# Queries and keys of the self-attention: stacked by transfers from tile to tile instead of through DRAM

### Which function is being tuned?

```python
def _L0_attn_ref(x, w_qkv, w_o):        # 32 heads of 16, 8 key/value heads
    qkv = x @ w_qkv
    ...
    xq = _apply_rope(xq)                # (b, 32, 128, 16)
    xk = _apply_rope(xk)                # (b, 8, 128, 16)
    keys = jnp.repeat(xk, 4, axis=1)
    values = jnp.repeat(xv, 4, axis=1)
    scores = jnp.einsum('bhsd,bhtd->bhst', xq, keys) * 0.25
    scores = jnp.where(causal, scores, -jnp.inf)
    probs = jax.nn.softmax(scores, axis=-1)
    out = jnp.einsum('bhst,bhtd->bhsd', probs, values)
    ...
    return out @ w_o

x = _layernorm(x + self_attention(x))
x = _layernorm(x + cross_attention(x, ctx))
x = _layernorm(x + feed_forward(x))
```

### Which lines change?

Each part of `qk_h` and `qk_l` is sent straight into its places in `qS` and `bd`: 8 transfers of 128 KB for the queries (half, repeat, part) and 8 of 64 KB for the keys. A transfer fills 16 partitions of the stacked tile. The spills, their semaphores and the scratch arrays are gone. ScalarE and VectorE now wait with the next batch's rounding until the stacks of the batch before have landed, where they waited for its spills. At the start, the 8 transfers of the first keys are issued after the spill of value tile 6 and ahead of that of tile 7.

```diff
-            def q_spill(n, l):
+            def q_stack(n, l):
                 if l:
                     sp.wait_ge(qk_l_ready, 2 * n + 1)
                 else:
                     sp.wait_ge(qk_h_ready, 2 * n + 1)
-                    if n > 0:
-                        sp.wait_ge(q_stacked, 64 * n)
+                    if n >= 2:
+                        sp.wait_ge(scores_ready, 8 * (n - 1))
                 for hp in range(2):
-                    sp.dma_start(q_d[hp, l], (qk_l if l else qk_h)[64 * hp:64 * hp + 64, 0:4, :]
-                                 .rearrange("p j t -> p (j t)").bitcast(F32)).then_inc(q_spilled, 16)
+                    for r in range(2):
+                        at = 64 * hp + 32 * r + 16 * l
+                        sp.dma_start(qS[n % 2][at:at + 16, :, :].rearrange("d (a j) t -> d a (j t)", a=4).bitcast(F32),
+                                     (qk_l if l else qk_h)[64 * hp:64 * hp + 64, 0:4, :]
+                                     .rearrange("p j t -> p (j t)").bitcast(F32)).then_inc(q_stacked, 16)
-            def k_spill(n, l):
+            def k_stack(n, l):
...
-                for r in range(2):
-                    sp.dma_start(k_d[l, r], (qk_l if l else qk_h)[:, 4, :].bitcast(F32)).then_inc(k_spilled, 16)
-            def q_stack(n):
-                sp.wait_ge(q_spilled, 64 * (n + 1))
-                if n >= 2:
-                    sp.wait_ge(scores_ready, 8 * (n - 1))
-                for hp in range(2):
-                    for r in range(2):
-                        at = 64 * hp + 32 * r
-                        sp.dma_start(qS[n % 2][at:at + 32, :, :].rearrange("p s t -> p (s t)").bitcast(F32),
-                                     q_d[hp].rearrange("l (d a) x -> (l d) (a x)", a=4)).then_inc(q_stacked, 16)
-            def k_stack(n):
-                sp.wait_ge(k_spilled, 64 * (n + 1))
-                if n < 2:
-                    sp.wait_ge(bd_cleared, n + 1)
-                else:
-                    sp.wait_ge(scores_ready, 8 * (n - 1))
+                    if n < 2:
+                        sp.wait_ge(bd_cleared, n + 1)
+                    else:
+                        sp.wait_ge(scores_ready, 8 * (n - 1))
                 for hp in range(2):
-                    sp.dma_start(bd[n % 2][64 * hp:64 * hp + 64, :, hp, :].bitcast(F32),
-                                 k_d.rearrange("l r (d g) t -> (l r d) g t", g=NG)).then_inc(k_stacked, 16)
+                    for r in range(2):
+                        at = 64 * hp + 32 * l + 16 * r
+                        sp.dma_start(bd[n % 2][at:at + 16, :, hp, :].bitcast(F32),
+                                     (qk_l if l else qk_h)[:, 4, :].bitcast(F32)).then_inc(k_stacked, 16)
...
                 if t == 5:
                     for l in range(2):
-                        q_spill(0, l)
+                        q_stack(0, l)
+                if t == 6:
                     for l in range(2):
-                        k_spill(0, l)
-                if t == 7:
-                    q_stack(0)
-                    k_stack(0)
+                        k_stack(0, l)
...
             for b in range(NB - 1):
-                for l in range(2):
-                    q_spill(b + 1, l)
                 if b == 0:
                     sp.wait_ge(wqkv_l_ready, KT)
                 for l in range(2):
-                    k_spill(b + 1, l)
-                q_stack(b + 1)
-                k_stack(b + 1)
+                    q_stack(b + 1, l)
+                for l in range(2):
+                    k_stack(b + 1, l)
...
             def self_scores(b, g):
-                pe.wait_ge(q_stacked, 64 * (b + 1))
-                pe.wait_ge(k_stacked, 32 * (b + 1))
+                pe.wait_ge(q_stacked, 128 * (b + 1))
+                pe.wait_ge(k_stacked, 128 * (b + 1))
...
             def qk_round(b, i):        # ScalarE; qk_rest of VectorE likewise
                 if b > 0:
-                    act.wait_ge(k_spilled if i else q_spilled, 64 * b)
+                    act.wait_ge(k_stacked if i else q_stacked, 128 * b)
```

More of the change, by code:

```diff
@@ L64, in bcast, with decoder_layer @@
     return a.to_broadcast([a.shape[0], n, a.shape[2]])
-def decoder_layer(nc, consts_d, x_d, xT_d, ctxT_d, wk_d, wv_d, wqkv_d, wo_d, wq_d, wd_d, fw_d, fm_d, out_d, v_d, q_d, k_d):
+def decoder_layer(nc, consts_d, x_d, xT_d, ctxT_d, wk_d, wv_d, wqkv_d, wo_d, wq_d, wd_d, fw_d, fm_d, out_d, v_d):
     with ExitStack() as ctx:
@@ L248, in decoder_layer @@
                                                           sem("v_two_ready"))
-        q_spilled, k_spilled, q_stacked, k_stacked = (sem("q_spilled"), sem("k_spilled"), sem("q_stacked"),
-                                                      sem("k_stacked"))
+        q_stacked, k_stacked = sem("q_stacked"), sem("k_stacked")
         bd_cleared = sem("bd_cleared")
@@ L470, in k_spill @@
                     sp.wait_ge(qk_h_ready, 2 * n + 2)
-                    if n > 0:
-                        sp.wait_ge(k_stacked, 32 * n)
-                for r in range(2):
-                    sp.dma_start(k_d[l, r], (qk_l if l else qk_h)[:, 4, :].bitcast(F32)).then_inc(k_spilled, 16)
-            def q_stack(n):
-                sp.wait_ge(q_spilled, 64 * (n + 1))
-                if n >= 2:
-                    sp.wait_ge(scores_ready, 8 * (n - 1))
+                    if n < 2:
+                        sp.wait_ge(bd_cleared, n + 1)
+                    else:
+                        sp.wait_ge(scores_ready, 8 * (n - 1))
                 for hp in range(2):
                     for r in range(2):
-                        at = 64 * hp + 32 * r
-                        sp.dma_start(qS[n % 2][at:at + 32, :, :].rearrange("p s t -> p (s t)").bitcast(F32),
-                                     q_d[hp].rearrange("l (d a) x -> (l d) (a x)", a=4)).then_inc(q_stacked, 16)
-            def k_stack(n):
-                sp.wait_ge(k_spilled, 64 * (n + 1))
-                if n < 2:
-                    sp.wait_ge(bd_cleared, n + 1)
-                else:
-                    sp.wait_ge(scores_ready, 8 * (n - 1))
-                for hp in range(2):
-                    sp.dma_start(bd[n % 2][64 * hp:64 * hp + 64, :, hp, :].bitcast(F32),
-                                 k_d.rearrange("l r (d g) t -> (l r d) g t", g=NG)).then_inc(k_stacked, 16)
+                        at = 64 * hp + 32 * l + 16 * r
+                        sp.dma_start(bd[n % 2][at:at + 16, :, hp, :].bitcast(F32),
+                                     (qk_l if l else qk_h)[:, 4, :].bitcast(F32)).then_inc(k_stacked, 16)
             x_load(0)
@@ L2005, in qk_rest @@
                 if b > 0:
-                    dve.wait_ge(k_spilled if i else q_spilled, 64 * b)
+                    dve.wait_ge(k_stacked if i else q_stacked, 128 * b)
                 if i:
@@ L2617 @@
     v_scratch = nc.dram_tensor("v_scratch", (NG, P, NB, P), F32, kind="Internal").ap()
-    q_scratch = nc.dram_tensor("q_scratch", (2, 2, 64, DM), F32, kind="Internal").ap()
-    k_scratch = nc.dram_tensor("k_scratch", (2, 2, P, P), F32, kind="Internal").ap()
-    decoder_layer(nc, *args, out, v_scratch, q_scratch, k_scratch)
+    decoder_layer(nc, *args, out, v_scratch)
     r = run_bass_kernel_spmd(nc, [arrays], core_ids=[0])
```

### Where does the old version spend its time?

How to read it: one execution, slowest core, us unless ns; L and a number is a source line. 1 busy time by engine, 2 the same in 40 slices (tenths; PEclk the granted TensorE clock), 3 DMA queues, 4 the chain that set the end, 5 groups by cost and what they waited for, 6 DMA issues and landing times.

```text
span 945.7 us, 15920 instructions
## 1 busy us (share of the span) xinstructions
PE 911.9 (96%) x4662; PEld 750.9 (79%) x4662; DVE 621.8 (66%) x2133; ACT 555.9 (59%) x1677; POOL 523.6 (55%) x501
## 2 busy tenths in 40 slices
PE   6899999998999999999999999999999999999996
PEld 5787777776688878888888888888877888888885
DVE  4745666676458564756656575575788898777657
ACT  5118888888554565665556565465566445555535
POOL 1515666655257466556656556564356498877513
PEclk9999999999999999999999999999999999999998
DMA  7686666664132242432324225142222233321102
GB/s 242 177 220 144 147 146 155 145 134 131 63 101 62 60 142 84 133 97 62 118 83 146 84 64 164 52 144 61 101 109 91 89 134 134 119 99 51 45 1 89
DMA packets 95524, 104.53 MB, mean 111 GB/s; under 512 B 6480, under 2 KB 70096, under 8 KB 94416
## 3 DMA queue, kind: packets, MB, share of 16 engines
q1 hardware_dynamic: 95280, 103.26, 37.3%
q10 hardware_dynamic: 160, 0.26, 0.1%
HBM read 90.92 MB, written 12.58 MB: 109 GB/s over the span
## 4 chain that ended last, share of the span: by engine, by line
PE 74%; DVE 7%; issue 6%; POOL 4%; ACT 4%; DMA 3%; SPq 1%; POOLq 0%; DVEq 0%; ACTq 0%
PE bank L648 14%; PE bank L650 14%; PE bank L649 13%; PE bank L908 5%; PE bank L970 4%; PE bank L969 4%; PE bank L967 4%; PE bank L1128 3%; PE bank L1127 3%; PE bank L1126 3%; PE bank L918 3%; POOL prob L1646 2%; ACT prob L1238 2%; DVE prob L2021 2%; PE bank L793 1%
## 5 line engine op out<-in xcount | busy, mean ns | idle before, releaser
L1646 POOL TENSOR_TENSOR prob<-prob,rinv 128x512 f32<-128x512 f32 x128 | 140.0, 1094 | 253.3 <-DVE rinv L2029 253.2
L1238 ACT ACTIVATE prob<-prob,nmax 128x128 f32<-128x128 f32 x512 | 198.5, 396 | 25.4 <-DVE nmax L2021 25.1
L2021 DVE CUSTOM_DVE_ANT_0 prob<-bank,consts 128x128 f32<-128x128 f32 x512 | 117.5, 285 | 49.0 <-issue 47.9
L648 PE MATMUL bank<-wd_h,aT_h 128*128 128x512 f32 x256 | 100.9, 394 | 3.4 <-DVE aT_l L2183 2.8
L2190 DVE TENSOR_TENSOR xs<-bank,xs 128x512 f32<-128x512 f32 x64 | 44.0, 688 | 87.4 <-PE bank L650 87.4
L1238 ACT ACTIVATION_READ_ACCUMULATOR prob<-prob,nmax 128x1 f32 x512 | 99.7, 195 | 0.0
L649 PE MATMUL bank<-wd_l,aT_h 128*128 128x512 f32 x256 | 99.7, 390 | 0.0
L650 PE MATMUL bank<-wd_h,aT_l 128*128 128x512 f32 x256 | 99.7, 389 | 0.0
L1323 ACT ACTIVATE aT_h<-bank 128x512 fp32r<-128x512 f32 x64 | 38.1, 596 | 84.9 <-PE bank L650 83.2
L2183 DVE TENSOR_TENSOR aT_l<-bank,aT_h 128x512 fp32r<-128x512 f32 x64 | 44.0, 687 | 38.3 <-ACT aT_h L1323 36.2
L908 PE MATMUL bank<-kT,qc 128*128 128x128 f32 x512 | 67.4, 275 | 0.0
(11 more groups left out here) (217 smaller groups left out, 2635.5 us busy)
## 6 DMA issues: line engine op xcount, KB each, us to landing
cw<-fw_dram SPq DMA_DIRECT2D x56, 192.0 KB, 2.8
cm<-fm_dram SPq DMA_DIRECT2D x56, 192.0 KB, 3.1
fw<-fw_dram SPq DMA_DIRECT2D x21, 512.0 KB, 3.9
fm<-fm_dram SPq DMA_DIRECT2D x21, 512.0 KB, 5.0
qS<-q_scratch SPq DMA_DIRECT2D x32, 256.0 KB, 4.7
wd_r<-wd_dram SPq DMA_DIRECT2D x32, 256.0 KB, 4.8
wraw<-wq_dram SPq DMA_DIRECT2D x12, 512.0 KB, 4.4
v_scratch<-v_st SPq DMA_DIRECT2D x16, 256.0 KB, 3.3
```

What stands on the lines that cost most here:

```text
L648: pe.matmul(out, lh, rh, start=first, stop=False)
L1238: a = act.activation(prob[:, i, e, :], prob[:, i, e, :], ACT.Exp, bias=nmax[:, i, e:e + 1], scale=-1.0, accum_out=rsum[:, i, e:e + 1])
L1646: pool.tensor_tensor(prob[:, i], prob[:, i], bcast(rinv[:, i, :], P, True), ALU.mult)\
L2021: m = dve.tensor_tensor_reduce(prob[:, i, e, :], score_bank[:, bass.ts(e, P)], cmask, -scale, 3.4e38, ALU.add, ALU.min, nmax[:, i, e:e + 1])
```

### How long did it take before?

| what | value |
|---|---|
| time, median of 3 runs (lowest, highest) | 946.83 us (946.17, 948.45) |
| the profiled execution: its time, its span | 947.45 us, 945.7 us |
| busy over the span: PE, DVE, ACT, POOL | 96%, 66%, 59%, 55% |
| granted TensorE clock, mean | 0.995 |
| DMA, mean over the span | 111 GB/s |
| DMA packets, MB moved | 95524, 104.53 MB |
| HBM read, written | 90.92 MB, 12.58 MB |

### What was predicted before the run?

TensorE was taken to bound the kernel from roughly 44 to 240 us. From 946.8 us, minus 0.8 for the first stop and plus 0.4 for the late spill at the start, came 946.4 us, between 943.8 and 949.8.

### Did it help?

Change in run time: +0.44%.

| | before | after |
|---|---|---|
| time, median us (lowest, highest) | 946.17 (945.72, 948.45) | 951.00 (949.80, 952.02) |
| the profiled execution: time, span | 947.45, 945.7 | 951.0, 949.1 |
| HBM read, written, MB | 90.92, 12.58 | 78.33, 6.29 |
| DMA share of 83 to 105.5 us, GB/s | 0.70, 154 | 0.76, 107 |

Five runs of each. The ratio is 1.0044, with a 95% interval of 1.0033 to 1.0056: the kernel became 3 to 5 us slower (4.8 us between the medians), where 946.4 us was forecast.

A forecast was written before the change was run, and what follows sets the result against it.

The forecast's parts named there:

- this path: At the start: value tile 7's spill leaves near 53.5 us, VectorE's copy waits until about 57, costing 0 to 1.5 us.
- some 5 us: At the start: TensorE turns batch 1's rotated queries some 5 us after they are ready, so a late copy costs little.
- The sum: Whole kernel: 946.8 us, minus 0.8 for the first stop, plus 0.4 for the start, is 946.4 us.
- 16 issues of about 0.5 us: Batch 3's stacking: 16 issues where there were 14, from 112.94 us on, the last leaving near 121.3.
- Three microseconds more of room: Batch 3: tiles ready near 125 us instead of near 128.3; those 3 us fall on nobody who waits.
- no later batch waits: The other seven batches show no stop for the stacking; the old round trip already fits with about 2 us to spare.
- The gain: Ahead of the very first scores: a single stop of 0.8 us charged to the stacking, saving 0.8 us at most.
- The strongest way to a slower time: Slow transfers into 16 partitions: stacks over 17 us, TensorE waits 1 us in each of 7 batches, 954 us.

### Why was the prediction wrong?

**The main cause.** At the start, the spill of value tile 7 waits in SyncE's program order behind the 8 transfers of the first keys. It leaves at 53.60 us and lands at 59.60. VectorE works in order: its copy of value tile 11 needs the place in the ring that this spill frees, and the rotation of the queries and keys of batch 1 stands behind the copy. TensorE stops 3.2 us ahead of turning these queries and runs at 1.2 GHz for some 4 us behind the stop, which costs 1.6 us more. That is 4.8 us, read in one execution, beside the 4.8 us between the medians, 951.00 and 946.17. With the spill alone put ahead of the keys, the changed kernel took 946.44 us; with the rotation alone put ahead of the copy, 946.12; the kernel before takes 946.23 beside them. So the transfers of the later seven batches, which both of these kernels still send from tile to tile, cost nothing that these runs can tell (their intervals reach 0.2% at most).

**The step that failed.** The forecast was 946.4 us, at most 949.8. The prediction named this path: the spill "leaves about 4.5 us later, near 53.5", the copy waits, the rotated queries follow. It put the copy's start at about 57 us and the cost at 0 to 1.5 us. The leaving was right (53.60). Mis-sized was the landing: 3.3 us or so after the issue were assumed, as when the spill stood in its old place, and 6.0 were measured. Ahead of the spill 1.5 MB of stacks had been issued since 42.57 us, the last 0.5 MB within 5 us; from 50 to 54 us the DMA engines were busy throughout and moved 164 GB/s. That alone carried the queries from ready at about 60 us to 62.9, while TensorE had come to them at 59.74. It takes no tile-to-tile transfer: with the stacks still loaded from DRAM and the same spill put behind them, it took 7.1 us to land. The slack of "some 5 us" was 4.3 us in the trace of before (ready at 56.90, turned at 61.25), and that execution had come late: it had run at a granted clock of 0.83 from 30 to 40 us. The changed kernel's execution reached the place 1.5 us earlier and had that much less slack.

**A term that was missing.** The sum priced a stop at its length. The lower clock behind it (granted 0.70 and 0.62 from 62.5 to 67.5 us) added 1.6 us to the 3.2.

**The issues.** 16 issues of about 0.5 us were reckoned; one left each 0.63 us, 64 KB ones as much as 128 KB ones, 10.2 us a batch. In batch 3 the last was issued at 125.8, and with some 5.9 us to landing the keys are in place near 131.7, 2 us ahead of their first scores at 133.66. Three microseconds more of room were forecast; reckoned in the same way the kernel before had 2.7 (last load issued at 120.9, 6.7 us to landing, scores at 130.34), so there was no gain. The direct way removed the first leg and gave its time back in slower issues and in landing times of 4.2 to 6.3 us for 64 and 128 KB, where 256 KB from DRAM had taken 4.7 to 6.8. The forecast that no later batch waits held all the same.

**The gain.** 0.8 us was credited for a stop that the waits of the kernel before put down to a transfer into the stacked queries, and the prediction placed it ahead of the very first scores. That reading was wrong: the first scores start at 60.65 us without a stop, and the one of 0.84 us stands at 213.76 us, ahead of the last scores of batch 6, whose tiles had long been in use, and behind a product that is followed by stops of 0.84 us elsewhere too. It had nothing to do with the stacks, and it is there after the change, at 217.21 us and 0.84 us long. The term was worth nothing.

**How much is the order alone?** With queries and keys through DRAM as before, and this one spill put behind the first stacks, the stop was 1.69 us, the clock stayed up, and the kernel took 948.06 us, 1.8 more than before. In the changed kernel the slower issues let the spill leave 3 us later still (53.60 against 50.61) and land 1.9 us later (59.60 against 57.74): enough for a stop of 3.2 us and the lower clock. Put later again, behind two more spills, the kernel through DRAM stopped 4.06 us and took 954.36.

**The other side.** The strongest way to a slower time was given as stacks of more than 17 us that stop TensorE in every batch. In batch 3 they took about 15.5 us from first issue to landing (116.26 to 131.7), so that way was nearer than it looked, but it was not the one that was taken.

### What carries over to other kernels?

When a change puts more or other transfers on a queue, look first for the transfers that now leave behind them, and for whoever frees a buffer by them; here one spill out of place cost all, and moving either it or the work behind the waiting copy gave all back. Price its landing by the load of the queue that stands ahead of it, not by its landing time in the old place. A saved round trip is worth nothing where its result was not waited for, and before a stop is credited to a change, its place in time has to be looked up, as the releaser that the profile names may only have come at the same moment. A stop of TensorE costs its length and, where the clock fell behind it here, 1.6 us more.

### What did the runs show of the hardware?

- Transfers from tile to tile, 64 rows of 2 KB or 128 rows of 512 bytes into 16 partitions, moved at 126 GB/s with all DMA engines busy (118 to 126 us), where the kernel before moved 197 in the same 8 us with its loads from DRAM at a DMA share of 0.94; from before to after, the stretch of a whole batch (105.5 to 127.5 us) went from 0.65 to 0.78 of DMA share while the rate fell from 149 to 111 GB/s. Sparing the DRAM did not free the DMA engines. The page SBUF — State Buffer of the Trainium skill, section "Door 1: The DMA port swizzle", has 16 partitions reach 4 of 16 ports, for about 109 GB/s, and the two halves of the partitions different ports. The 126 GB/s lie near this figure; that alternating the halves between transfers gave 129 speaks neither for nor against it, as some seven to ten transfers were under way in either order.
- Such transfers left SyncE one each 0.63 us (four in 2.47 to 2.53 us), whatever their size; in batch 3 two spills of the same tiles to DRAM took 0.79 to 1.12 us, 0.40 to 0.56 each.
- A 256 KB spill landed 3.3 us after its issue behind the spills of queries and keys, 6.0 us behind the tile-to-tile transfers and 7.1 us behind as many bytes of loads from DRAM.
- The granted clock fell behind stops of TensorE of 3.21 us and 4.06 us (to 0.62 and 0.55 in stretches that followed) and not behind one of 1.69. The length does not settle it: a stop of 2.92 us left the clock at 1.00, and in the same execution it was 0.83 in the ten microseconds around one of 2.66.
